# Queries and keys of the first attention projected turned, 512 tokens at a time

## What was changed

The projection is turned: the weights are the stationary operand and 512 tokens the moving one, so q and k come out with the head's 128 numbers on the partitions, as the scores want them. Each of the four units of a head (q of the first 512 tokens, k of them, q and k of the others) is a sum of three float32r terms, of weights and inputs that are split into a high and a low part; the inputs are split once, the weights once for a head. The units are projected in the odd steps of the head before, between scores and transposes. The rotation works on 128x512 tiles: two products in the odd step, the third and the sum in the even step behind it, the split in the next odd step. PE's transposes of q and k are gone. Buffers are reused in places (`rope_a`, `rope_b`, `rope_r`, `probsT` lie in tiles no longer needed), and the second layer's modulation row is allocated later.

```diff
+                def project(h, u, j, n):
                     wait_pos(pe, ab_done, n)
-                    pe.wait_ge(w_ready[u], 16 * h + 32 - 16 * u)
-                    for k in range(KD):
-                        pe.matmul(pj_ps[:, 0:DH], hT[:, k, i * P:(i + 1) * P], w_q[u][:, k, :],
-                                  start=(k == 0), stop=(k == KD - 1))
-                    pe.matmul(pj_ps[:, DH:2 * DH], ckvT[:, i * P:(i + 1) * P], w_k[u][:],
-                              start=False, stop=True, skip_group_check=True).then_inc(proj_done, 1)
-                def turn_qk(n, b, g):
...
-                    for j in range(2):
-                        mm = pe.transpose(o_ps[:, (2 + j) * P:(3 + j) * P], rope_r[b][:, j, :], ident[:])
+                    if j == 0:
+                        pe.wait_ge(w_split, h + 1)
+                    parts = [(k, hT_hi[:, k, half(j)], hT_lo[:, k, half(j)]) for k in range(KD)]
+                    if j % 2:
+                        parts = [(KD, ckvT_hi[:, half(j)], ckvT_lo[:, half(j)])]
+                    for m, (k, x_h, x_l) in enumerate(parts):
+                        pe.matmul(pj_ps[:], w_hi[u][:, k, :], x_h, start=(m == 0), stop=False)
+                        pe.matmul(pj_ps[:], w_lo[u][:, k, :], x_h, start=False, stop=False)
+                        mm = pe.matmul(pj_ps[:], w_hi[u][:, k, :], x_l, start=False, stop=(m == len(parts) - 1))
+                    mm.then_inc(proj_done, 1)
...  PE's step: behind the scores, ahead of the transposes
+                    if i % 2:
+                        hn, un, j, n = unit(h, i, u)
+                        if coming(hn):
+                            project(hn, un, j, n)
...
-                    if real(hn):
-                        project(hn, tn, un, n)
...  DVE
+                def rope_first(j, n):
+                    dve.wait_ge(proj_done, n + 1)
+                    wait_pos(dve, rope_done, n - 1)
+                    dve.tensor_tensor(rope_a[j % 2], pj_ps[:], rope[:, 0, half(j)], ALU.mult)
+                    dve.tensor_tensor(rope_b[j % 2][0:P // 2], pj_ps[P // 2:P, :], rope[P // 2:P, 1, half(j)], ALU.mult)
+                def rope_second(j):
+                    dve.tensor_tensor(rope_b[j % 2][P // 2:P], pj_ps[0:P // 2, :], rope[0:P // 2, 1, half(j)], ALU.mult).then_inc(ab_done, 1)
+                def split_weights(h, u):
+                    dve.wait_ge(w_hi_done, h + 1)
+                    dve.scalar_tensor_tensor(w_lo[u][:, 0:KD, :], w_qk[:, 0:KD, :], DH ** -0.5, w_hi[u][:, 0:KD, :], ALU.mult, ALU.subtract)
+                    dve.tensor_tensor(w_lo[u][:, KD, :], w_qk[:, KD, :], w_hi[u][:, KD, :], ALU.subtract).then_inc(w_split, 1)
...  DVE's step
                         dve.wait_ge(pv_done, g - 2)
                         dve.tensor_copy(outT[:, ho, to * P:(to + 1) * P], o_ps[:, 0:P]).then_inc(o_copied, 1)
-                    if real(hn):
-                        rope_products(tn, n, (i + LAG) % 2)
+                    if i % 2 == 0:
+                        hn, un, j, n = unit(h, i - 1, u)
+                        if coming(hn):
+                            rope_second(j)
+                    if i == 0 and coming(h + 1):
+                        split_weights(h + 1, 1 - u)
+                    if i % 2 == 1:
+                        hn, un, j, n = unit(h, i, u)
+                        if coming(hn):
+                            rope_first(j, n)
...  ACT: first in its odd step (high_qk), first in step 0 (high_weights)
+                def high_qk(u, j, n):
+                    act.wait_ge(rope_done, n + 1)
+                    act.activation(qk_hi[u][:, j % 2, half(j)], rope_r[j % 2], ACT.Copy).then_inc(qk_hi_done, 1)
...  POOL
+                    pool.tensor_tensor(rope_r[j % 2], rope_a[j % 2], rope_b[j % 2], ALU.add).then_inc(rope_done, 1)
...
+                    pool.tensor_tensor(qk_lo[u][:, j % 2, half(j)], rope_r[j % 2], qk_hi[u][:, j % 2, half(j)], ALU.subtract).then_inc(qk_split, 1)
```

More of the change, by code:

```diff
@@ L113, in _ @@
                     dve.wait_ge(mod_ready, n + 1)
-                    dve.tensor_copy(modv[:, 0, n * 512:(n + 1) * 512], ps[n][:]).then_inc(mod_copied, 1)
+                    dve.tensor_copy(modv[0][:, n * 512:(n + 1) * 512], ps[n][:]).then_inc(mod_copied, 1)
                 dve.wait_ge(mod_copied, 3)
-                finish_modulation(dve, modv[:, 0].rearrange("p (a b d) -> p a b d", a=2, b=3), gneg, gsign, gate_step)
+                finish_modulation(dve, modv[0][:].rearrange("p (a b d) -> p a b d", a=2, b=3), gneg, gsign, gate_step)
 class NormSems:
@@ L309, in ps @@
             return ctx.enter_context(nc.psum_tensor(name, [P, 512], F32))
-        w_q = [sb(f"w_q{b}", [P, KD, DH]) for b in range(2)]
-        w_k = [sb(f"w_k{b}", [P, DH]) for b in range(2)]
+        w_qk = sb("w_qk", [P, KD + 1, DH])
+        w_hi = [sb(f"w_hi{b}", [P, KD + 1, DH], F32R) for b in range(2)]
+        w_lo = [sb(f"w_lo{b}", [P, KD + 1, DH], F32R) for b in range(2)]
+        hT_hi, hT_lo = sb("hT_hi", [P, KD, T], F32R), sb("hT_lo", [P, KD, T], F32R)
+        ckvT_hi, ckvT_lo = sb("ckvT_hi", [P, T], F32R), sb("ckvT_lo", [P, T], F32R)
         qk_hi = [sb(f"qk_hi{b}", [P, 2, T], F32R) for b in range(2)]
         qk_lo = [sb(f"qk_lo{b}", [P, 2, T], F32R) for b in range(2)]
[L315 to L320, removed]
+        probs = [sb(f"probs{b}", [P, (5 + b) * P]) for b in range(4)]
+        rope_a = [hT[:, 0, b * 512:(b + 1) * 512] for b in range(2)]
+        rope_b = [hT[:, 1, b * 512:(b + 1) * 512] for b in range(2)]
+        rope_r = [ckvT[:, b * 512:(b + 1) * 512] for b in range(2)]
+        probsT = [wv_t[:, b * NT:(b + 1) * NT, :] for b in range(2)]
         nmax, rowsum, rinv = sb("nmax", [P, 4]), sb("rowsum", [P, 4]), sb("rinv", [P, 4])
@@ L329, in sem @@
             return sems[-1]
-        w_ready = [sem("w_ready0"), sem("w_ready1")]
-        proj_done, ab_done, rope_done, qk_turned, qk_copied, qk_split = (
-            sem(n) for n in ("proj_done", "ab_done", "rope_done", "qk_turned", "qk_copied", "qk_split"))
+        w_ready = sem("w_ready")
+        x_hi, x_lo, x_lo1, w_hi_done, w_split = (sem(n) for n in ("x_hi", "x_lo", "x_lo1", "w_hi_done", "w_split"))
+        proj_done, ab_done, rope_done, qk_hi_done, qk_split = (
+            sem(n) for n in ("proj_done", "ab_done", "rope_done", "qk_hi_done", "qk_split"))
         s_ready, max_done, exp_done, recip_done, norm_done = (
@@ L373, in real, with unit, coming, half @@
             return not isinstance(h, int) or 0 <= h < H
+        def unit(h, i, u):
+            if i < 0:
+                h, i, u = h - 1, i + NT, 1 - u
+            return h + 1, 1 - u, i // 2, 4 * (h + 1) + i // 2
+        def coming(h):
+            return not isinstance(h, int) or 1 <= h < H
+        def half(j):
+            return slice(j // 2 * 512, (j // 2 + 1) * 512)
         with nc.Block() as block:
@@ L378, in _, with load @@
             def _(sp):
[L379 to L389, removed]
+                def load(h):
+                    wait_pos(sp, w_split, h)
+                    sp.dma_start(w_qk[:, 0:KD, :], wq_d[:, :, bass.ds(h * DH, DH)]).then_inc(w_ready, 16)
+                    sp.dma_start(w_qk[:, KD, :], wk_d[:, bass.ds(h * DH, DH)]).then_inc(w_ready, 16)
@@ L391, in _ @@
+                load(0)
+                with sp.Fori(1, H) as h:
+                    load(h)
             @block.tensor
             def _(pe):
-                def project(h, i, u, n):
+                def project(h, u, j, n):
                     wait_pos(pe, ab_done, n)
-                    pe.wait_ge(w_ready[u], 16 * h + 32 - 16 * u)
-                    for k in range(KD):
-                        pe.matmul(pj_ps[:, 0:DH], hT[:, k, i * P:(i + 1) * P], w_q[u][:, k, :],
-                                  start=(k == 0), stop=(k == KD - 1))
-                    pe.matmul(pj_ps[:, DH:2 * DH], ckvT[:, i * P:(i + 1) * P], w_k[u][:],
-                              start=False, stop=True, skip_group_check=True).then_inc(proj_done, 1)
@@ L404, in turn_qk @@
-                def turn_qk(n, b, g):
-                    pe.wait_ge(rope_done, n + 1)
-                    wait_pos(pe, o_copied, g - 3)
-                    wait_pos(pe, qk_copied, n)
-                    for j in range(2):
-                        mm = pe.transpose(o_ps[:, (2 + j) * P:(3 + j) * P], rope_r[b][:, j, :], ident[:])
-                    mm.then_inc(qk_turned, 1)
+                    if j == 0:
+                        pe.wait_ge(w_split, h + 1)
+                    parts = [(k, hT_hi[:, k, half(j)], hT_lo[:, k, half(j)]) for k in range(KD)]
@@ L413, in step @@
                 def step(h, i, u):
                     g = h * NT + i
-                    hn, tn, un, n = at(h, i + LAG, u)
                     hp, tp, up, _ = at(h, i - 2, u)
                     hv, tv, _, _ = at(h, i - 3, u)
-                    hl = at(h, i + LAG - QLAG, u)[0]
-                    if real(hl):
```

(99 more changed lines are left out.)

## The program it belongs to

```python
q = (x @ wq).reshape(B, T, H, Dh)          # T = 1024, H = 16, Dh = 128
c_kv = x @ w_down                          # [T, 128]
kv_up = (c_kv @ w_up).reshape(B, T, H, 2 * Dh)
k, v = (kv_up[..., :Dh], kv_up[..., Dh:])
q = _apply_rope(q, 0)                      # r1 = x1*cos - x2*sin, r2 = x1*sin + x2*cos
k = _apply_rope(k, 0)
scores = jnp.einsum('bqhd,bkhd->bhqk', q, k) * scale
scores = jnp.where(causal[None, None, :, :], scores, -jnp.inf)
attn = jax.nn.softmax(scores, axis=-1)
out = jnp.einsum('bhqk,bkhd->bqhd', attn, v)
```

## Baseline

| | |
|---|---|
| median of 3 executions | 949.34 us (949.18 to 950.0) |
| the profiled execution, its own time | 949.69 us |
| its span in the profile | 947.6 us |
| PE busy in the span | 841.4 us (89%) |
| DVE / ACT / POOL busy | 547.0 / 393.0 / 372.8 us |

### One profiled run, no edit

One profiled execution on the slowest core, in us unless ns is written; L12 is line 12 of the kernel. 1 busy time (PEld: TensorE's weight loads), 2 busy tenths in 40 slices (PEclk: granted clock), 3 DMA queues, 4 the chain that ended last, 5 costly groups with the idle time before them and its releaser, 6 DMA issues. The chain is left out here.

```text
span 947.6 us, 18360 instructions
## 1 busy us (share of the span) xinstructions
PE 841.4 (89%) x6080; PEld 721.6 (76%) x6080; DVE 547.0 (58%) x1418; ACT 393.0 (41%) x906; POOL 372.8 (39%) x480
## 2 busy tenths in 40 slices
PE   4899999999999999999998954899378895999996
PEld 1489999999999999999888942566237684788886
DVE  4356666666665666666546537775763765454444
ACT  1275555555555656555562222222162313322221
POOL 0076566666656666666510001121210222334431
PEclk9799999999999999999999966899669795899998
DMA  7000000000000000000000082686200100111101
GB/s 299 18 9 10 10 9 8 0 8 8 8 8 8 8 0 8 8 8 0 1 1 1 1 287 70 184 283 208 87 0 1 62 1 1 53 59 47 50 25 44
DMA packets 23144, 45.07 MB, mean 48 GB/s; under 512 B 4288, under 2 KB 15936, under 8 KB 22464
## 3 DMA queue, kind: packets, MB, share of 16 engines
q1 hardware_dynamic: 22336, 42.45, 13.9%
q0 software_dynamic: 768, 2.10, 0.9%
HBM read 42.44 MB, written 2.10 MB: 47 GB/s over the span
## 5 line engine op out<-in xcount | busy, mean ns | idle before, releaser
L571 POOL TENSOR_TENSOR rope_r<-rope_a,rope_b 128x256 f32<-128x256 f32 x128 | 93.3, 729 | 194.5 <-DVE rope_b L489 161.2
L455 PE MATMUL o_ps<-probsT,ckv 128*128 128x128 f32 x1152 | 151.9, 277 | 1.9 <-DVE outT L517 0.5
L455 PEld LDWEIGHTS o_ps<-probsT,ckv 128*128 128x128 f32 x1152 | 138.6, 192 | 5.5 <-issue 4.7
L505 DVE TENSOR_REDUCE nmax<-s_ps 128x1 f32<-128x128 f32 (+7 forms) x128 | 96.5, 754 | 44.7 <-PE s_ps L433 44.5
L588 POOL TENSOR_SCALAR probs<-probs,rinv 128x128 f32<-128x128 f32 (+7 forms) x128 | 95.4, 745 | 10.5 <-DVE rinv L501 10.4
L554 ACT ACTIVATE probs<-s_ps,nmax 128x128 f32<-128x128 f32 (+7 forms) x128 | 94.7, 740 | 10.7 <-DVE nmax L505 6.7
L547 ACT ACTIVATE probsT<-t_ps 128x512 f32<-128x512 f32 (+3 forms) x128 | 66.2, 518 | 76.8 <-PE t_ps L443 75.7
L577 POOL TENSOR_TENSOR qk_lo<-turned,qk_hi 128x256 fp32r<-128x256 f32 x128 | 93.4, 730 | 4.7 <-ACT turned L534 4.7
L533 ACT ACTIVATE qk_hi<-o_ps 128x256 fp32r<-128x256 f32 x128 | 49.2, 385 | 92.3 <-PE o_ps L410 90.3
L443 PE MATMUL t_ps<-ident,probs 128*128 128x128 f32 x576 | 84.7, 274 | 0.2 <-POOL probs L588 0.2
L399 PE MATMUL pj_ps<-w_q,hT 128*128 128x128 f32 x512 | 79.4, 278 | 3.8 <-DMA w_k<-in_w_k 3.5
(11 more groups left out here) (267 smaller groups left out, 1928.1 us busy)
## 6 DMA issues: line engine op xcount, KB each, us to landing
e_up<-in_w_up SPq DMA_DIRECT2D x16, 768.0 KB, 5.1
e_dn<-in_w_dn SPq DMA_DIRECT2D x16, 384.0 KB, 6.4
wu<-in_w_up SPq DMA_DIRECT2D x14, 320.0 KB, 3.0
wo<-in_wo_p SPq DMA_DIRECT2D x1, 2048.0 KB, 10.3
w_q<-in_wq_split SPq DMA_DIRECT2D x16, 128.0 KB, 2.1
wd<-in_w_dn SPq DMA_DIRECT2D x14, 128.0 KB, 2.1
wmod<-in_L_wmod SPq DMA_DIRECT2D x1, 1536.0 KB, 6.3
wmod<-in_wmod_p SPq DMA_DIRECT2D x1, 1536.0 KB, 6.6
```

Source lines behind the costliest of these rows:

```text
L455: mm = pe.matmul(o_ps[:, 0:P], ckv[:, kb, :], probsT[tv % 2][:, kb, :], start=(kb == 0), stop=(kb == tv))
L505: dve.tensor_reduce(nmax[:, i % 4:i % 4 + 1], scores_view(i % 2, i)[0], mybir.AxisListType.XY, ALU.max, negate=True).then_inc(max_done, 1)
L571: pool.tensor_tensor(rope_r[r][:], rope_a[b][:], rope_b[b][:], ALU.add).then_inc(rope_done, 1)
```

## Measured

Slower: a run takes 2.9% more time than it did.

| | before | after |
|---|---|---|
| median of the executions | 949.44 us | 976.09 us (973.65 to 979.63) |
| ratio, 95% interval | | 1.029 (1.0261 to 1.0318) |
| the profiled execution, its own time | 949.69 us | 974.45 us |
| its span | 947.6 us | 972.6 us |
| PE busy | 841.4 us | 806.6 us |

A forecast was written before the change was run, and what follows sets the result against it. PE was taken to bound the attention of layer 0. Over 15 heads, 2.8 us of losses less 2.7 us saved, plus 2 us once, made about 3 us slower: 952 us, 934 to 968 in 8 of 10 cases.

The forecast's parts named there:

- PE's own work: Layer 0 attention: 7.2 us a head removed, 4.1 us and some 0.3 us added; falls about 2.7 us a head, 41 us over 15.
- waits for DVE behind the value product: Projections in odd steps wait for DVE's third rotation product, done after the even step's value copy; 2.1 us a head with weight split.
- the two sides: Per head in the loop: 2.8 us lost to waits and hold-ups against 2.7 us of PE work saved.
- Waits of 0.5 us in step 3 and of 0.15 us in step 5: PE ahead of the projection, scores covering by estimate only 0.85 and 1.2 us of the 1.35 us until release.
- POOL's long sums holding up the exponentials: 1.4 us sums on POOL delay ACT's exponentials and DVE behind them; 0.7 us a head, an estimate.
- DVE's split of the next head's weights: Step 1, 384 columns on top of the wait for the rotation: 0.6 us by its share of the 512-column product.
- the wait in step 1: PE ahead of the projection: 0.85 us for the third rotation product plus 0.6 us for the weight split, 1.45 us.
- full clock throughout: PE shown at 9 tenths at full clock in layer 0 attention; no term for a lower clock in the sum.
- The preparation ahead of the loop: Splitting the inputs once ahead of the loop over the heads: 2 us.

## Review

### Why the prediction went the right way and fell short

The forecast was 952 us, 934 to 968, and the kernel took 976.09 us: outside the range.

The main cause: the projection stands in PE's queue where DVE cannot have cleared its way. Each projection needs DVE's third rotation product (and in step 1 the split weights), DVE does these behind the copy of the previous step's value product, and PE has only 0.7 to 1.4 us of scores to do meanwhile. That makes 52.2 us of waits in the loop and, through the idle time, a loss of some 10 to 14 us at half clock, against some 41 us of saved PE work. With the projection alone put back behind the value product, the kernel took 912.17 us, 0.9604 (0.958 to 0.9628) of the kernel before: the whole loss, and 38 us of gain, hang on that place.

- PE's own work was forecast to fall by 2.7 us for a head, 41 us in all, from a spacing of 0.23 us of the new products. That held: the new products come every 0.23 us, and with the projection moved behind the value product the loop was 43.6 us shorter than before.
- Most of it was forecast to turn into waits for DVE behind the value product. That was the right mechanism. That the sign came out right was in part luck: the two sides were forecast within 0.1 us a head of each other, and slower got a chance of 0.48 against 0.38 for faster. Waits of 0.5 us in step 3 and of 0.15 us in step 5 were forecast; 0.45 and 0.66 us were measured.
- The 0.7 us a head that were added for POOL's long sums holding up the exponentials did not come that way. No wait of PE in the loop is one for an exponential; the half microsecond too much in step 5 is DVE's own queue, where the first two rotation products push the row maximum and all behind it. With the third rotation product done right behind the first two the waits of steps 3 and 5 fell from 16.6 to 0.7 us over the loop.
- The term that failed is DVE's split of the next head's weights, put at 0.6 us by its share of a product's columns, with POOL left out. It took 1.69 us (318.46 to 320.15), and the wait in step 1 was 2.53 us where 1.45 were forecast: 35.6 us in 14 waits (the first head had none) where 15 x 1.45 = 21.8 us were forecast, 14 us more. DVE's second weight product has both inputs in SBUF and was held until POOL's rotation sum ended: 1.35 us against 0.28 us with POOL idle. The trace of the kernel before had such a case, 1.65 us against 0.43 at the median, but none of its rows went into the sum. With the split done ahead of the third rotation product, so that POOL's sum starts later, it took 0.28 us again, the wait was 1.60 us, and the kernel took 956.77 us. The Trainium skill, GPSIMD Engine Reference, section "8. Key points", says that POOL shares its SBUF interfaces with VectorE and that VectorE instructions with two SBUF inputs meet it there; the trace agrees, with those 0.28 and 1.35 us.
- The second failure is a missing term: the prediction reckoned at full clock throughout. Behind the step-1 wait of every second head PE ran at 0.51 of full speed, the 1.2 GHz level, for some 3 us. With ten products that nobody reads put into that wait the loop's clock was 1.00 and the kernel took 969.25 us, though DVE was done no earlier. The Trainium skill, TensorE: Matmul & The Clock Gate, section "What's actually happening", has half speed as the state of rest and activity as what lifts it; the trace agrees, with 0.51 behind 2.4 us of idleness (behind every second wait; why not behind each stays open) and 1.00 where they are filled.
- The preparation ahead of the loop was put at 2 us. The loop began 3.7 us later (3.9 to 6.0 us in the four profiled variants with the same preparation), and 3 of the some 14 us lost at half clock lie in its first six microseconds. Part of it may be the same collision, which no run separates: one split of inputs took 2.44 us beside POOL's and 0.68 us alone, and the first rotation stood behind it.

Added up against the forecast of 952 us: 14 us for the wait behind the split, 10 to 14 us of clock and 2 us at the start, less 4 us for the smaller waits (1.11 us a head measured against 1.35 forecast with the term for POOL's sums), give 974 to 978 us; 976.09 were measured.

### What to carry to other kernels

A shorter instruction stream on the bounding engine can lose all it saves where a new dependence on another engine is put in front of it: look for the point in the queue at which the other engine is done, which here was the end of the step, behind the value product, worth 64 us (976.09 to 912.17). Before pricing an elementwise product on DVE, look where its inputs lie and what POOL does at that moment; moving the split of the weights ahead of the third rotation product was worth 19 us (976.09 to 956.77). And where a wait on PE is new, price the clock behind it as well as the wait.

### What the hardware showed that was not expected

- A DVE product with both inputs in SBUF that met a running POOL product did not share time with it, it ended 0.15 and 0.56 us behind POOL's end: 0.28 us became 1.35 us, 0.68 us became 2.44 us. The engine that began first went on: DVE's first weight product, 0.05 us ahead of POOL's sum, kept its 0.43 us, and that sum took 1.49 us, against 1.27 to 1.29 us elsewhere in the loop. DVE products with an input in PSUM kept their 0.69 us beside POOL.
- A wait of some 2.5 us in each head halved the clock behind every second one only, for some 3 us; with that wait filled, the shorter ones of steps 3 and 5 (17.4 us in 30 waits) left the loop's clock at 1.00.
- A DVE product on 64 partitions took as long as one on 128 (684 and 685 ns a product of 512 columns, by the page after), so the rotation's two half products cost two whole ones.
